# Input projection on two PSUM tiles in turn, one depthwise tile on TensorE, sigmoids together, new issue orders

**Trace summary.** How to read it: one execution, slowest core, us unless ns; L and a number is a source line. 1 busy time by engine, 2 the same in 40 slices (tenths; PEclk the granted TensorE clock), 3 DMA queues, 4 the chain that set the end, 5 groups by cost and what they waited for, 6 DMA issues and landing times.

```text
span 1067.0 us, 8700 instructions
## 1 busy us (share of the span) xinstructions
PE 762.5 (71%) x2763; PEld 395.0 (37%) x2763; DVE 700.8 (66%) x1244; ACT 316.1 (30%) x792; POOL 175.2 (16%) x232
## 2 busy tenths in 40 slices
PE   0498528769995497979985788688974788654455
PEld 0133104355332245464322454453322455521332
DVE  6777375336889865747889763468987853477344
ACT  1000035500012475410112675301103686121343
POOL 1101005622000045212000143111000162110000
PEclk9999669899997698989997787899997899885655
DMA  9887100744650002735620000855530000100000
GB/s 372 296 286 257 48 0 1 212 134 142 229 177 0 15 1 75 242 122 179 199 92 15 0 1 1 229 176 174 196 133 0 1 1 18 59 0 1 0 1 15
DMA packets 36185, 109.39 MB, mean 103 GB/s; under 512 B 3740, under 2 KB 11932, under 8 KB 35996
## 3 DMA queue, kind: packets, MB, share of 16 engines
q1 hardware_dynamic: 25212, 90.23, 26.2%
q10 hardware_dynamic: 10912, 18.45, 4.9%
HBM read 100.79 MB, written 7.86 MB: 102 GB/s over the span
## 4 chain that ended last, share of the span: by engine, by line
PE 35%; DVE 34%; DMA 15%; ACT 9%; issue 4%; POOL 1%; SPq 1%; ACTq 0%; DVEq 0%; POOLq 0%
DVE arena L1092 12%; DMA ring<-pool_dram 11%; PE px L421 11%; DVE ring L1076 5%; PE px L435 3%; PE pc L643 2%; PE pb L484 2%; ACT arena L809 2%; DMA arena<-y_dram 2%; DVE ln L1027 2%; PE pc L616 1%; PE pb L534 1%; PE pa L513 1%; PE px L453 1%; PE pb L535 1%
## 5 line engine op out<-in xcount | busy, mean ns | idle before, releaser
L421 PE MATMUL px<-ring,wsym 128*96 128x512 f32 (+1 forms) x592 | 272.3, 612 | 39.8 <-DVE ring L1076 37.9
L1076 DVE TENSOR_TENSOR ring<-rep,ring 128x1024 f32<-128x1024 f32 x144 | 172.7, 1225 | 48.0 <-DMA ring<-pool_dram 46.9
L1092 DVE SCALAR_TENSOR_TENSOR arena<-arena,kept 128x1024 f32<-128x1024 f32 (+1 forms) x160 | 188.0, 1175 | 3.9
L421 PEld LDWEIGHTS px<-ring,wsym 128*96 128x96 f32 (+1 forms) x592 | 95.8, 167 | 199.8 <-issue 146.7
L1445 POOL TENSOR_TENSOR arena<-arena 128x384 f32<-128x384 f32 x64 | 74.0, 1175 | 72.9 <-ACT arena L799 72.8
L1415 POOL COPY arena<-arena 128x1024 f32<-128x1024 f32 (+1 forms) x8 | 15.4, 1955 | 404.6 <-PE px L435 404.6
L1134 DVE TENSOR_TENSOR arena<-pa,kept 128x256 f32<-128x256 f32 x64 | 26.5, 420 | 80.7 <-PE pa L513 80.7
L1459 POOL COPY arena<-arena 32x128 f32<-32x128 f32 x128 | 48.7, 381 | 156.7 <-PE pa L513 151.5
L435 PE MATMUL px<-arena,kept 128*128 128x512 f32 (+1 forms) x64 | 41.4, 781 | 34.3 <-ACT arena L778 18.5
L484 PE MATMUL pb<-kept,arena 128*128 128x384 f32 x128 | 55.7, 517 | 0.8 <-ACT arena L799 0.7
L598 PE MATMUL pc<-arena,kept 128*96 128x512 f32 x48 | 32.5, 815 | 28.8 <-ACT arena L880 28.8
(11 more groups left out here) (217 smaller groups left out, 1179.2 us busy)
## 6 DMA issues: line engine op xcount, KB each, us to landing
ring<-pool_dram SPq DMA_DIRECT2D x144, 512.0 KB, 4.9
rep<-pool_dram SPq DMA_DIRECT2D x12, 512.0 KB, 5.5
pool_dram<-pooled SPq DMA_DIRECT2D x24, 128.0 KB, 2.7
y_dram<-arena ACTq DMA_DIRECT2D x32, 96.0 KB
arena<-y_dram ACTq DMA_DIRECT2D x8, 384.0 KB, 4.4
kept<-kept_dram ACTq DMA_DIRECT2D x1, 2395.5 KB, 14.0
rep<-pool_dram SPq DMA_DIRECT2D x8, 256.0 KB, 8.2
x<-x_dram SPq DMA_DIRECT2D x4, 384.0 KB, 4.1
```

The costliest lines, as they stand in the source:

```text
L421: last = mm(px[0:C, cs], wsym[0:k, t * C:(t + 1) * C], slot(n)[0:k, cs], start=(t == 0), stop=(t == NPAIR - 1), skip_group_check=True)
L1076: v.tensor_tensor(slot(n, k), first, slot(n, k), mul).then_inc(ev["pair_pp"], 1)
L1092: ins = v.scalar_tensor_tensor(img(acc), src, w, img(acc), mul, add)
```

**Starting point.**

| | before |
|---|---|
| device time, median of 3 runs | 1069.63 us (1058.83 to 1071.62) |
| time of the profiled execution | 1068.88 us |
| its span | 1067.0 us |
| busy PE, DVE, ACT, POOL | 762.5, 700.8, 316.1, 175.2 us |
| mean granted TensorE clock | 0.863 of full speed |
| chain that ended last, by engine | PE 35%, DVE 34%, DMA 15%, ACT 9%, issue 4% |
| largest parts of that chain by line | depthwise L1092 12%, ring transfers 11%, pair matmuls L421 11%, pair products L1076 5% |

**Task.**

```python
def reference(x, ...):                       # x: (4, 96, 32, 32)
    x = x + L0(gn(x))     # 3x3 mean, then y_o = sum_cd w[o,c,d] p_c p_d: 37 tiles of channel pairs
    x = x + L1(gn(x))
    t = tokens(x)         # layers 2 and 3 on 1024 tokens of 96 channels
    t = t + attn(ln(t)); t = t + ffn(ln(t))  # twice
    return from_tokens(t)

def L1(x):
    xz = einsum('bchw,oc->bohw', x, in_proj_w)       # 96 -> 192 + 192
    xi, z = split(xz)
    xi = silu(depthwise3x3(xi, conv_w) + conv_b)     # 192 channels: tiles of 128 and 64
    dbc = x_proj(xi in four directions)              # dt, b, c of the scan
    y = scan(dbc, xi)
    u = layer_norm(y) * z
    t = relu(bn(conv1x1(u, c1_w)))                   # 192 -> 384: three tiles of 128
    t = relu(bn(depthwise3x3(t, c2_w)))              # the three tiles again
    t = conv1x1(t, c3_w)                             # 384 -> 96
    return t + t * squeeze_excite(t)
```

**Patch.** The input projections write pa and pb in turn, so a projection waits for the copy of the one before the last, and the x projection writes one half of the image into pa and the other into pb. The z copies move ahead of the sigmoids in ScalarE's program, and both sigmoids follow the second convolution. px is left to layer 0, whose group norm no longer waits for the end of the input stage. For the last image alone, the third c2 tile is done by TensorE: ScalarE builds nine diagonal 128x128 matrices of its weights, and 18 matmuls of 512 columns accumulate the taps in px. GpSimd zeroes the border of the layer 0 pad earlier. The digit strings of PE, ACT and DVE are new.

```diff
 ORDERS = {   # first lines of each; the rest of the strings is new as well
     "pe":
-        "1000000000000003003333333330000000000000000000000000000000000000000000033000000000000000003300000000"
-        "0000333333311333333331131333333313333313333311000001011122222222222022200220202002200202202203022200"
+        "1303333333330000003333003000003000000000000000000000000000300000300300300300000000000000000000000003"
+        "3000000000000333331111331113333313333313333313333000101011002222232223333333332222220022202002200022"
...
     "dve":
-        "2300000000000000000000000000003333333003333300003003000000000000000300300000000011111111133133333111"
+        "2303030303333030000000000000030303033003330030033003300330030000000000000000030030000000001111111111"
...
+        diag = rows(23, 1.125).rearrange("p (t e) -> p t e", t=9)
...
-        P0 = [px[:, 0:HL], px[:, HL:L]]
+        PAB = [pa, pb]
...
             def group_norm(g, s):                          # TensorE
-                if g == "g0" and s:
-                    pe.wait_ge(ev["tb_wh"], s * 2)
-                    pe.wait_ge(ev["tc_sb"], s * 2)
+                if s:
+                    pe.wait_ge(ev["l0_out" if g == "g0" else "c1_act"], s * (2 if g == "g0" else 3))
                 pe.wait_ge(ev[g + "_sum"], s + 1)
-                p, t = px, g_tiny[g]
+                p, t = px if g == "g0" else pa, g_tiny[g]
...
                 def project(i, m):
-                    if i:
-                        pe.wait_ge(ev["in_copied"], s * 4 + i)
+                    if i >= 2:
+                        pe.wait_ge(ev["in_copied"], s * 4 + i - 1)
                     for h, cs in halves:
-                        last = mm(px[0:m, cs], W["w_in"][:, i * 128:i * 128 + m], full(12)[:, cs], start=True, stop=True)
+                        last = mm(PAB[i % 2][0:m, cs], W["w_in"][:, i * 128:i * 128 + m], full(12)[:, cs], start=True, stop=True)
...
                 for h, cs in halves:
                     for t in range(2):
-                        if h:
-                            pe.wait_ge(ev[("tb_wh", "tc_sb")[t]], s * 2 + 1)
-                        mm(P0[t], W["w_xp"][:, t * 128:(t + 1) * 128], xi[0][:, cs], start=True, stop=False)
-                        mm(P0[t], W["w_xp"][:, 256 + t * 128:256 + (t + 1) * 128], full(3)[:, cs],
+                        out = PAB[h][:, t * HL:(t + 1) * HL]
+                        mm(out, W["w_xp"][:, t * 128:(t + 1) * 128], xi[0][:, cs], start=True, stop=False)
+                        mm(out, W["w_xp"][:, 256 + t * 128:256 + (t + 1) * 128], full(3)[:, cs],
                            start=False, stop=True).then_inc(ev["proj"], 1)
...
                     last.then_inc(ev["c1_mm"], 1)
                     yield "c1"
+                if s == NB - 1:
+                    pe.wait_ge(ev["l0_out"], 2 * NB)
+                    pe.wait_ge(ev["c1_act"], s * 3 + 3)
+                    pe.wait_ge(ev["diag"], 9)
+                    for t in range(9):
+                        for h, cs in halves:
+                            src = pads2[:, 2, t // 3 + h * HW // 2:t // 3 + (h + 1) * HW // 2, t % 3:t % 3 + HW]
+                            last = mm(img(px[:, cs]), diag[:, t, :], src, start=(t == 0), stop=(t == 8), skip_group_check=True)
+                        if t % 3 == 2 and t < 8:
+                            yield "c2"
+                    last.then_inc(ev["c2_pe"], 1)
+                    yield "c2"
...
             def layer1_in(s):                              # ScalarE
...
-                act.wait_ge(ev["conv"], s * 2 + 1)
+                for i in range(2):
+                    if s:
+
+                        act.wait_ge(ev["c1_mm"], s * 3)
+                    act.wait_ge(ev["inproj"], s * 4 + 3 + i)
+                    fn(z[i], PAB[i][0:(128, EB)[i], :], ACT.Copy).then_inc(ev["in_copied"], 1)
+                    yield "in"
+                act.wait_ge(ev["conv"], s * 2 + 2)
                 fn(conv_sig[0], conv_acc[0], ACT.Sigmoid, bias=col("conv_b", 0)).then_inc(ev["xi_sig"], 1)
-                yield "convb"
-                act.wait_ge(ev["conv"], s * 2 + 2)
                 fn(conv_sig[1], conv_acc[1], ACT.Sigmoid, bias=col("conv_b", 1)).then_inc(ev["xi_sig"], 1)
                 nc.scalar.preload_act_table_set(LOG_EXP)
-                for i in range(2):
-                    if s:
-
-                        act.wait_ge(ev["c1_mm"], s * 3)
-                    act.wait_ge(ev["inproj"], s * 4 + 3 + i)
-                    fn(z[i], px[0:(128, EB)[i], :], ACT.Copy).then_inc(ev["in_copied"], 1)
-                    yield "in"
...
             def layer1_out(s):                             # ScalarE
+                if s == NB - 1:
+                    for t in range(9):
+                        fn(diag[:, t, :], W["k_id"], ACT.Identity, scale=col("c2_w", 9 * 2 + t)).then_inc(ev["diag"], 1)
...
-                    act.wait_ge(ev["c2_dve"], s * 3 + m + 1)
-                    fn(c2_acc[m], c2_acc[m], ACT.Relu, scale=dcol(D_S2 + m), bias=dcol(D_B2 + m)).then_inc(ev["c2_act"], 1)
+                    of_pe = s == NB - 1 and m == 2
+                    if of_pe:
+                        act.wait_ge(ev["c2_pe"], 1)
+                    else:
+                        act.wait_ge(ev["c2_dve"], s * 3 + m + 1)
+                    fn(c2_acc[m], px[:, :] if of_pe else c2_acc[m], ACT.Relu, scale=dcol(D_S2 + m), bias=dcol(D_B2 + m)).then_inc(ev["c2_act"], 1)
...
             def layer1_out(s):                             # VectorE
-                for m in range(3):
+                for m in range(3 if s + 1 < NB else 2):
                     dve.wait_ge(ev["c1_act"], s * 3 + m + 1)
                     yield from depthwise(own_d, s, c2_acc[m], pads2[:, m], HW, m, "c2_w", "c2_dve", "c2")
...
             g.memset(rows(13, 2), 0.0).then_inc(ev["pad_zero"], 1)     # GpSimd
+            pool.wait_ge(ev["pair_pp"], NPAIR)
+            edge()
             wh_copy(0)
             for s in range(NB):
-                if s + 1 < NB:
-                    pool.wait_ge(ev["pair_pp"], (s + 1) * NPAIR)
-                    edge()
...
                 g.memset(rows(6, 4)[:, 0:3 * PW * PW], 0.0).then_inc(ev["pad2_zero"], 1)
+                if s + 2 < NB:
+                    pool.wait_ge(ev["pair_pp"], (s + 2) * NPAIR)
+                    edge()
```

More of the change, by code:

```diff
@@ L109 @@
  lm_st lm_ve lm_rs lm_n lm_tr lm_e lm_u setup_act
- c1_mm c1_act c2_dve c2_act c3_mm t3 se1 se1_r se2 se2_e l1_out
+ c1_mm c1_act c2_dve c2_act c2_pe diag c3_mm t3 se1 se1_r se2 se2_e l1_out
  xt xt_sb ln_st ln_ve ln_rs ln_nm ln_n ga ga_sb xn_tr xn_sb pv pv_sb vk vkm m1 m1s am ams att ao
@@ L127 @@
     "pe":
-        "1000000000000003003333333330000000000000000000000000000000000000000000033000000000000000003300000000"
-        "0000333333311333333331131333333313333313333311000001011122222222222022200220202002200202202203022200"
-        "0000000003333333330202222020020000200202220000000000000000003332232232202220022000322020000000000330"
-        "0000000000033333331133131313333333133333333333101001001011122222222222222000222200002200202202203022"
-        "2000000000000033333333302022220200200002020222000000000000000000002202020022002220002200032200323000"
@@ L133 @@
-        "0000000003333333113331133111333313333333333333333331000101011022222222222222000222200002200202202200"
-        "2220000000000000000202222020020020200222000000000000000000022202022002220022000022020000000000000001"
-        "11111111111222222222222222222222222222222222222222222222222222222",
-    "act":
[L137 to L143, removed]
@@ L144 @@
-    "dve":
-        "2300000000000000000000000000003333333003333300003003000000000000000300300000000011111111133133333111"
[L146 to L152, removed]
+        "1303333333330000003333003000003000000000000000000000000000300000300300300300000000000000000000000003"
@@ new lines @@
+        "3000000000000333331111331113333313333333313333000101011002222232223333333332222220022202002200200022"
+        "0000000000000000032020000032220300300300300300000000000000222022202020200222000000022202322330000000"
+        "0000022232233223311211311133333313333333313333333101001122000230222223333333332222222222222022202000"
+        "2220000000000000000300003202200220020020023202220030030030030000000000300022200200220022200022000220"
+        "0300000000000032333311113111333331333333331333333333101001122002220220222222222222202220220002220000"
@@ new lines @@
+        "0000000000000002020200220020020020200222000000000000000000202220022002220022000022020000000000000001"
+        "11111111111111222222222222222222222222222222222222222222222222222222",
+    "act":
+        "0123303333333333333333333333333333333333333333333333300000000000000000000000000000000000000000000000"
+        "0000000000000000000111111111110100101011002222222223223333333333333333333333333333333333333333333333"
```

(43 more changed lines are left out.)

**After the run.** Change in run time: -2.7%.

The changed kernel takes 1037.93 us, the median of 4 runs (1033.73 to 1040.81), against 1068.58 us before (also 4 runs), 30.6 us less. The ratio is 0.9725, 95% interval 0.9654 to 0.9797; ratios here are taken over the runs in their faster state and are not the quotient of the medians. The profiled execution took 1033.73 us, the fastest of the four; its span is 1031.9 us, where it was 1067.0. So the two traces lie 35.1 us apart, and differences read from them add up to that and not to 30.6.

A forecast was written before the change was run, and what follows sets the result against it. Three places had their own limits: VectorE's lone tile at the end, work ahead of the x projection, and layer 0's pairs, capped by VectorE. Gains of 10 + 13 + 16 = 39 us, less 5, gave 1035 us, between 1013 and 1056.

The forecast's parts named there:

- The end of the last image: Last image's third c2 tile, alone on VectorE for 11.2 us: nearly all leaves the chain, 10 us gained.
- The input stages: Between convolution and x projection: z copy, projection and copy move under the convolution, 13 us gained in four images.
- 1.5 us for the sigmoids: Input stage: sigmoids in a row give back some 1.5 us of the near 6 us moved under the convolution.
- 1 us for the clock: Input stage: a slower clock for the x projection gives back perhaps 1 us.
- Earlier pairs: Next image's layer 0 starts earlier with px free: 10 us in image 0, 3 in each of the next two.
- The sum: Whole kernel: 10 + 13 + 16 = 39 us gained, less 5, giving 1035 us.
- the 5 us taken off: Whole kernel: 5 us deducted from the summed gain for steps that now wait in a fixed order.

**Why the total was right and two of its three terms were not.**

The measured outcome, 30.6 us faster (1068.58 to 1037.93), has two causes. The new issue orders, with the PSUM tile px left to layer 0 of the next image, bring 20.8 us: with the old strings and all the rest of the change the kernel took 1058.76 us. The third c2 tile of the last image on TensorE brings 8.6 us: with that tile back on VectorE it took 1046.51 us. The rest of the change, two accumulators, early z copies, sigmoids in a row, brings nothing by itself that these runs can show. But the new orders use the free px (in image 0 five pairs are accumulated in it ahead of the scan), and no run has them without it, so the 20.8 us belong to both.

1. The end of the last image was to give 10 us, since 18 matmuls at 0.86 us run beside VectorE's second tile. Right: they took 15.69 us, ended 0.08 us after that tile (946.31 and 946.24), and the stretch from the layer norm to the end of layer 1 fell from 56.1 to 45.5 us.

2. The input stages were to give 13 us in four images, because z copy, projection and copy, 5.7 us in image 0, leave the path to the x projection. Wrong in size and in sign: the four stages became 9.2 us longer. From the end of the convolution to the x projection they gained 4.6 us in all (31.8 to 27.2). Behind the start of the x projection they lost 7.1 (40.7 to 47.8), and between the end of layer 0 and the end of the convolution 6.7. This last loss is mainly image 0's, 7.8 us there, with layer 0's pooling and first pairs inside the convolution; with the old strings and the rest of the change, image 0's stage was 1.8 us shorter than before, but the four together were 2.1 us longer. The last image has no layer 0 beside it: 54.9 us became 56.2, with the old strings too. The path left is real, but it was short there (the x projection started 2.7 us after VectorE's last operation, at 842.60 and 839.89), and three things took it back, counted from the end of the convolution:
   - With both sigmoids behind the convolution, and GpSimd's copy beside them, the convolution's output came after 6.1 us instead of 3.8. The copy, which used to wait for the z projection, now starts with VectorE's last two operations; they take 3.05 us beside it, and took 1.52 again when the copy was made to wait. The Trainium skill (SBUF — State Buffer, Who interferes with whom) says that a VectorE instruction with two SBUF inputs contends with a GpSimd instruction that reads SBUF. By that rule the trace agrees, 3.05 against 1.52 us.
   - The z projection used to run right ahead of the x projection. Now TensorE idles for 4.57 us there, and the granted clock in its first 5.2 us is 0.50, 1.2 GHz, where it was 1.00, 2.4 GHz: six records of 512 columns start 0.86 us apart instead of 0.43. With two and a half matmuls put ahead of it the clock was 1.00 again and the last input stage 2.2 us shorter. In image 0 it went the other way: pairs now run ahead of the x projection, and it lasts 7.1 us for 9.4.
   - Steps of layers 2 and 3 stand between the two halves of the x projection, on ScalarE 1.1 us (821.74 to 822.83 on the chain). It lasts 10.6 us from its first matmul to its last, and lasted 7.6.

   The prediction had set aside 1.5 us for the sigmoids and 1 us for the clock, and did not ask who else had been waiting for the z projection. A released wait also starts others: here a copy on another engine, beside which two VectorE operations took twice as long.

3. Earlier pairs were to give 16 us: 10 in image 0 and 3 in each of the next two, with the input stages counted apart. The direction was right, and so was the count in image 0 (13 pairs ahead of the scan's end on TensorE where 4 stood). The sizes were not: without the input stages the gains are 13.5, 1.7 and 17.0 us, too much priced in image 1 and far too little in image 2. With the input stages the three images gain 8.2, 0.1 and 16.0 us from one end of layer 0 to the next. Pairs were priced as TensorE time moved to a gap (1.75 us each). That left out the start of the stream. In image 2 the pooled image was ready only at 666.2 us, in the midst of the scan, and its first product began at 688.1; this trip through DRAM stood on the chain that ended last, TensorE stood in the scan for 8.05 us, and with the old strings the wait was back (8.4 us). The change pools in the input stage, the trip leaves the chain, and the wait is 1.62 us. How much of the 17.0 us this is stays open.

4. The sum, 1035 us with a range of 1013 to 1056, held the time, but by luck: a loss of 9 us where 13 of gain stood was made up by 18 more from the scans and what follows them, and by the 5 us taken off.

What stays open is which moves within the strings matter. Moving layer 0 back in the new strings of images 1 and 2 cost 62 us (1100.13), far more than the whole gain; moving it forward in the old strings of image 2 cost some 7 us (1066.04 for 1058.76), though TensorE's wait was gone: pooling and steps of layers 2 and 3 then stood between the x projection and its copies on VectorE, and the trip through DRAM stayed on the chain. Both break strings that were laid as one, so the share of layer 0's early start in images 1 and 2 can't be told from that of the end of layer 1 and of layers 2 and 3. In image 0 no step of layers 2 and 3 exists before the end of layer 0 of image 1, so the earlier start, with the end of layer 1 laid around it, is alone at work. It is worth 4.9 us: the stretch between the two ends took 202.4 us with the old strings and the rest of the change, and takes 197.5. Further runs with the same image 0 agree: 203.3 us with the old strings, 198.4 and 196.6 with the new ones.

**What to carry to other kernels.**

Price a wait that is taken away by what starts in its place: look up who else was released by it, what runs beside that, and at what clock the next work then runs. In a program with one fixed order for each engine, a step that comes before its data stops all that stands behind it, so look for the first step of each background chain with a long idle time and for the transfer that it waits for; but lay the order anew as a whole, since a step moved alone can cost more than its wait. Work put on an idle engine at the end of the program was the surest gain here: its time could be counted from rows.

**What the runs showed of the hardware.**

- A VectorE operation on 64x512 fp32 with two SBUF inputs takes 0.76 us alone (two in 1.52), and two take 3.05 us while a GpSimd copy of 128x1024 runs: the first 0.74, the second 2.28. The copy took 2.35 us beside them and 1.92 when it started behind them in the last image.
- In the last image, fp32 matmul records of 512 columns started 0.86 us apart after 4.57 us of idle time on TensorE, and 0.43 us apart when two and a half matmuls ended 0.25 us before them. In image 1 the same matmuls ended 2.72 us before, and the first records stayed 0.85 us apart. So a projection that leaves the path can slow the one that follows it.
- The share of granted clock in the stretch from the layer norm to the end of layer 1 of the last image rose from 0.71 to 0.91 with the 18 matmuls in it, and the c3 matmuls right behind them ran at 0.43 us a record (12 in 5.16 us), where the last four had taken 3.36 before.
